# Another order of the engines' work in the prologue and the tail of a graph network's first half

**Trace summary.** The page is one execution under the profiler, slowest core; times in us unless marked ns, Lnnn a source line. Parts: engine busy times, 40 slices in busy tenths (PEclk is TensorE's granted clock), DMA queues, the critical chain, the costliest instruction groups (busy, mean ns, idle before and its releaser), DMA issues.

```text
span 651.0 us, 9376 instructions
## 1 busy us (share of the span) xinstructions
PE 623.1 (96%) x3551; PEld 527.9 (81%) x3551; DVE 535.8 (82%) x511; ACT 413.9 (64%) x338; POOL 7.6 (1%) x17
## 2 busy tenths in 40 slices
PE   6888999999899999999999999999999999999897
PEld 4677888888767888888888888888888887996564
DVE  5996799997888888888888888888888885676774
ACT  5655677776657677677767777767776771361463
POOL 1000000000000000000000000000000000000000
PEclk9999999999999999999999999999999999999999
DMA  8992988897865999999999999999999995574000
GB/s 348 415 427 104 387 348 347 356 369 304 345 255 206 377 372 363 344 378 360 365 348 372 372 370 338 369 382 350 359 364 376 359 376 202 191 251 186 0 2 26
DMA packets 22495, 201.21 MB, mean 309 GB/s; under 512 B 2757, under 2 KB 3141, under 8 KB 7882
## 3 DMA queue, kind: packets, MB, share of 16 engines
q1 hardware_dynamic: 22474, 200.93, 79.6%
HBM read 200.52 MB, written 0.39 MB: 309 GB/s over the span
## 4 chain that ended last, share of the span: by engine, by line
PE 74%; DVE 13%; ACT 7%; issue 3%; DMA 2%; POOL 0%; SPq 0%; ACTq 0%
PE ps L1223 19%; PE ps L1225 19%; PE ps L1224 19%; ACT whi L453 5%; DVE wlo L756 4%; DVE wlo L814 3%; PE ps L1537 3%; DMA raw<-stream_d 2%; PE ps L1331 2%; PE ps L1472 2%; PE ps L1644 1%; PE ps L1652 1%; PE ps L1661 1%; PE ps L1403 1%; PE ps L1278 1%
## 5 line engine op out<-in xcount | busy, mean ns | idle before, releaser
L756 DVE TENSOR_TENSOR wlo<-raw,whi 128x3072 fp32r<-128x3072 f32 (+2 forms) x107 | 347.7, 3251 | 52.1 <-ACT whi L453 51.4
L453 ACT ACTIVATE whi<-raw 128x3072 fp32r<-128x3072 f32 (+2 forms) x107 | 287.5, 2688 | 58.5 <-PE ps L1225 58.5
L1223 PE MATMUL ps<-whi,xTh 128*128 128x512 f32 (+2 forms) x470 | 184.3, 392 | 5.6 <-DVE wlo L756 1.7
L1224 PE MATMUL ps<-wlo,xTh 128*128 128x512 f32 (+2 forms) x470 | 178.8, 380 | 0.0
L1225 PE MATMUL ps<-whi,xTl 128*128 128x512 f32 (+2 forms) x470 | 178.6, 380 | 0.0
L1223 PEld LDWEIGHTS ps<-whi,xTh 128*128 128x128 f32 x470 | 88.7, 189 | 24.0 <-DVE wlo L814 3.8
L1225 PEld LDWEIGHTS ps<-whi,xTl 128*128 128x128 f32 x470 | 88.7, 189 | 18.2
L1223 PE MATMUL ps<-whi,oTh 128*128 128x384 f32 x292 | 99.6, 341 | 2.9 <-DVE oTl L930 2.0
L1224 PEld LDWEIGHTS ps<-wlo,xTh 128*128 128x128 f32 x470 | 88.6, 188 | 16.1
L1224 PE MATMUL ps<-wlo,oTh 128*128 128x384 f32 x292 | 98.1, 336 | 0.0
L1225 PE MATMUL ps<-whi,oTl 128*128 128x384 f32 x292 | 98.1, 336 | 0.0
(11 more groups left out here) (278 smaller groups left out, 516.6 us busy)
## 6 DMA issues: line engine op xcount, KB each, us to landing
raw<-stream_d SPq DMA_DIRECT2D x111, 1536.0 KB, 8.4
raw<-stream_d SPq DMA_DIRECT2D x18, 768.0 KB, 12.2
hTs<-rows_d SPq DMA_DIRECT2D x4, 384.0 KB, 11.1
gqm<-rows_d SPq DMA_DIRECT2D x4, 384.0 KB, 11.6
raw<-stream_d SPq DMA_DIRECT2D x1, 1472.5 KB, 6.1
raw<-stream_d SPq DMA_DIRECT2D x1, 1280.0 KB, 7.2
pa<-rows_d SPq DMA_DIRECT2D x3, 384.0 KB, 12.4
gz<-rows_d SPq DMA_DIRECT2D x3, 384.0 KB, 12.7
```

Of the source, the lines that this page charges most:

```text
L453: nc.scalar.activation(whi[:, k % S, 0:n], raw[:, k % R, 0:n], ACT.Copy).then_inc(hi_ready, 1)
L756: V.tensor_tensor(wlo[:, k % S, 0:n], raw[:, k % R, 0:n], whi[:, k % S, 0:n].bitcast(F32), ALU.subtract).then_inc(lo_ready, 1)
L1223: mm(out, sh, wh, start=first, stop=False, skip_group_check=shared)
L1224: mm(out, sh, wl, start=False, stop=False, skip_group_check=shared)
```

**Old kernel.**

- time, median of 3 runs: 652.84 us (651.49 to 653.31)
- the profiled execution, its own time: 652.79 us
- its span in the profile: 651.0 us
- PE busy: 623.1 us (96%)
- DVE busy: 535.8 us (82%)
- ACT busy: 413.9 us (64%)
- DMA, mean over the span: 309 GB/s

**Computes.**

```python
def gat_conv(x, src, dst, W, a_src, a_dst, b, heads, out_ch):
    n = x.shape[0]
    h = (x @ W).reshape(n, heads, out_ch)
    alpha_src = jnp.einsum('nhc,hc->nh', h, a_src)
    alpha_dst = jnp.einsum('nhc,hc->nh', h, a_dst)
    e = jax.nn.leaky_relu(alpha_src[src] + alpha_dst[dst], NEG_SLOPE)
    m = jax.ops.segment_max(e, dst, num_segments=n)
    p = jnp.exp(e - m[dst])
    denom = jax.ops.segment_sum(p, dst, num_segments=n)
    alpha = p / denom[dst]
    msg = h[src] * alpha[:, :, None]
    return jax.ops.segment_sum(msg, dst, num_segments=n).reshape(n, heads * out_ch) + b

def mix(x, Wqkv, Wp, bp, w_q, w_k):
    q, k, v = ...                               # x @ Wqkv.T, 12 heads
    alpha = softmax(einsum('bhnc,hc->bhn', q, w_q) * SCALE)
    global_q = einsum('bhn,bhnc->bhc', alpha, q)
    p = global_q[:, :, None, :] * k
    beta = softmax(einsum('bhnc,hc->bhn', p, w_k) * SCALE)
    global_k = einsum('bhn,bhnc->bhc', beta, k)
    u = global_k[:, :, None, :] * v
    return u_flat @ Wp.T + bp + q_flat

xn = layernorm(x)
x = x + gat_conv(elu(gat_conv(xn, ...)), ...) + mix(xn)      # the stages that the change touches
x = x + moe_ffn(layernorm(x))                                # 8 routed experts and a shared one
...                                                          # the second layer
```

**Change tried.** The input x is loaded in two halves and chunk 0 in three pieces of 1,024 columns, which ACT and DVE convert one by one and PE uses two blocks at a time. ACT converts chunk 9 before it copies head 0's transpose, converts chunk 7 in halves around a copy, splits chunk 10, and converts chunk 30 before the eighth head's `o_hi`. DVE takes the low parts of chunks 2, 3, 5, 7, 9 and 29 in halves with the small operations of the softmaxes between them, subtracts chunk 4 before it takes the edge counts, and does half of chunk 32 before the residual sum and half after the layer norm. PE puts small steps between the two halves of chunks 5 and 7, moves the bias matmuls from the end of the tail to the wait for chunk 28, changes some counts of `keep_busy` (dummy matmuls), and starts chunks 32 and 33 on their first halves.

```diff
@@ -60,7 +60,9 @@
 SPREAD = (5, 4, 7)
 WHOLE = 3 * D
-HALVED = (0, 1, 2, 3, 5, 7)
+HALVED = (1, 2, 3, 5, 7)
+PIECE = 1024
+LO_HALVED = HALVED + (FFN0, FFN0 + 1)
 BLOCK = [(j, P * i) for j, n in enumerate((4, 2, 4, 2, 4)) for i in range(n)] + [(1, 0), (1, P)]
@@ -183,8 +185,11 @@
         lo_ready = sem("lo_ready")
         used = sem("used")
-        x_in = sem("x_in")
+        x_in = [sem("x_in_first"), sem("x_in_second")]
         first_in = {c: sem(f"first_in{c}") for c in HALVED}
+        pieces_in = [sem("pieces_in0"), sem("pieces_in1")]
+        pieces_hi = sem("pieces_hi")
+        pieces_lo = sem("pieces_lo")
         first_hi = sem("first_hi")
         first_lo = sem("first_lo")
@@ -337,8 +342,11 @@
                 sp.dma_start(raw[:, c % R, a:SLOT], stream_d[c, :, a:SLOT]).then_inc(landed[c % R], 16)
 ...
-            sp.dma_start(xres[:], x_d).then_inc(x_in, 16)
-            load_halves(0)
+            for half in range(2):
+                sp.dma_start(xres[:, half * HALF:(half + 1) * HALF], x_d[:, half * HALF:(half + 1) * HALF]).then_inc(x_in[half], 16)
+            for i in range(3):
+                sp.dma_start(raw[:, 0, i * PIECE:(i + 1) * PIECE], stream_d[0, :, i * PIECE:(i + 1) * PIECE]).then_inc(
+                    pieces_in[i] if i < 2 else landed[0], 16)
             load_halves(1)
             sp.dma_start(edg[:, 0:16].bitcast(I32), src_d).then_inc(edges_in, 16)
@@ -533,9 +541,19 @@
                 hi_half(c, 1)
 ...
-            hi_half(0, 0)
+            def hi_piece(i):
+
+                if i < 2:
+                    act.wait_ge(pieces_in[i], 16)
+                else:
+                    act.wait_ge(landed[0], 16)
+                a = slice(i * PIECE, (i + 1) * PIECE)
+                copy(whi[:, 0, a], raw[:, 0, a], pieces_hi if i < 2 else hi_ready)
+
+            hi_piece(0)
             xT_hi(1)
-            hi_half(0, 1)
+            hi_piece(1)
+            hi_piece(2)
             hi_halves(1)
             hi_halves(2)
@@ -544,25 +562,28 @@
             qkv_copy(2, 2)
             hi_halves(5)
+            qkv_copy(3, 3)
             mix_softmax(2)
-            qkv_copy(3, 3)
             his(6)
+            hi_half(7, 0)
+            qkv_copy(4, 7)
             act.wait_ge(mix_pe, 2)
             copy(mixa, ps[:, 5, 256:268], mix_act)
-            qkv_copy(4, 7)
-            hi_halves(7)
+            hi_half(7, 1)
             h_copy(0, 0, 0, used, 6)
             his(8)
             h_copy(0, 0, 1, used, 7)
+            his(9)
             hT_copy(0)
             mix_softmax(6)
-            his(9)
             act.wait_ge(mix_pe, 5)
             copy(mixa, ps[:, 5, 256:268], mix_act)
             h_copy(1, 1, 0, used, 8)
+            act.wait_ge(landed[10 % R], landed_at(10))
+            nc.scalar.activation(whi[:, 10 % S, halves2[0]], raw[:, 10 % R, halves2[0]], ACT.Copy)
             soft_exp(1)
-            his(10)
             h_copy(1, 1, 1, used, 9)
+            copy(whi[:, 10 % S, halves2[1]], raw[:, 10 % R, halves2[1]], hi_ready)
             AT_copy(1)
             hT_copy(1)
@@ -597,8 +618,8 @@
             his(29)
             elu_exp(8)
+            his(30)
             o_hi(8, 1, o6_used)
-            his(30)
             his(31)
             act.wait_ge(g_out, 1)
@@ -802,14 +823,24 @@
                                 xres[:].rearrange("p (a n) -> p a n", a=2), ALU.add).then_inc(bias_added, 1)
 ...
-            dve.wait_ge(x_in, 16)
+            dve.wait_ge(x_in[0], 16)
             stats_half(0)
+            dve.wait_ge(x_in[1], 16)
             link(stats_half(1))
             layernorm(1)
 ...
+            def lo_part(c, half):
+
+                dve.wait_ge(hi_ready, c + 1)
+                a = slice(half * (SLOT // 2), (half + 1) * (SLOT // 2))
+                return V.tensor_tensor(wlo[:, c % S, a], raw[:, c % R, a], whi[:, c % S, a].bitcast(F32), ALU.subtract)
+
             def lo_half(c, half):
 ...
-                dve.wait_ge(hi_ready if half else first_hi, c + 1 if half else HALVED.index(c) + 1)
+                if c in HALVED and not half:
+                    dve.wait_ge(first_hi, HALVED.index(c) + 1)
+                else:
+                    dve.wait_ge(hi_ready, c + 1)
                 a = slice(half * (SLOT // 2), (half + 1) * (SLOT // 2))
                 V.tensor_tensor(wlo[:, c % S, a], raw[:, c % R, a], whi[:, c % S, a].bitcast(F32),
@@ -819,19 +850,32 @@
                 lo_half(c, 1)
 ...
-            lo_half(0, 0)
+            def lo_piece(i):
+
+                if i < 2:
+                    dve.wait_ge(pieces_hi, i + 1)
+                else:
+                    dve.wait_ge(hi_ready, 1)
+                a = slice(i * PIECE, (i + 1) * PIECE)
+                V.tensor_tensor(wlo[:, 0, a], raw[:, 0, a], whi[:, 0, a].bitcast(F32),
+                                ALU.subtract).then_inc(pieces_lo if i < 2 else lo_ready, 1)
+
+            lo_piece(0)
             xT_lo(1)
-            lo_half(0, 1)
+            lo_piece(1)
+            lo_piece(2)
             lo_halves(1)
+            lo_half(2, 0)
             dve.wait_ge(edges_in, 32)
             dve.wait_ge(consts, 4)
 ...
             for i in range(2):
                 V.tensor_tensor(soh[i], *onehot_of(8 * i), ALU.is_equal).then_inc(onehots, 1)
-            lo_halves(2)
+            lo_half(2, 1)
+            lo_half(3, 0)
             for i in range(2):
                 V.tensor_tensor(doh[i], *onehot_of(16 + 8 * i), ALU.is_equal).then_inc(onehots, 1)
-            lo_halves(3)
+            lo_half(3, 1)
 ...
             def head_scores():
@@ -861,23 +905,27 @@
             link(V.tensor_tensor(xn[:], qkv[:, 0:D], pa[:, 0:D], ALU.mult))
             head_scores()
+            los(4)
             dve.wait_ge(count_out, 1)
             V.tensor_tensor(cnt[:], ps[:, 4, 0:P], ident[:], ALU.add).then_inc(cnt_ready, 1)
+            mix_max(1)
+            lo_half(5, 0)
             dve.wait_ge(cnt_ready, 1)
-            los(4)
-            mix_max(1)
             mix_norm(1)
-            lo_halves(5)
+            lo_half(5, 1)
             link(mix_weigh(2, qkv[:, 0:D]))
             dve.wait_ge(wk_in, 16)
             V.tensor_tensor(xn[:], xn[:], wkb, ALU.mult).then_inc(mix_dve, 1)
             los(6)
-            lo_halves(7)
+            lo_half(7, 0)
             dve.wait_ge(qkv_copied, 4)
             dve.wait_ge(mix_pe, 3)
             link(V.tensor_tensor(halves(xn[:]), ps[:, 5:7, 0:HALF], halves(qkv[:, D:2 * D]), ALU.mult))
             head_scores()
+            lo_half(7, 1)
+            mix_max(4)
             los(8)
+            mix_norm(3)
             V.tensor_scalar(cneg[:], cnt[:], 0.5, BIG, ALU.is_lt, ALU.mult)
             dve.wait_ge(small_in, 16)
@@ -932,17 +980,16 @@
             V.memset(al[:, 2:3], 0.0).then_inc(row_free, 1)
             alpha_diag(0)
-            mix_max(4)
-            mix_norm(3)
-            los(9)
+            lo_part(9, 0)
             scores(1, ps[:, 4, P:2 * P], zt1, al[:, 1:2])
             mix_weigh(4, qkv[:, D:2 * D]).then_inc(mix_dve, 1)
             weights(1, zt1)
-            los(10)
+            lo_part(9, 1).then_inc(lo_ready, 1)
             dve.wait_ge(mix_pe, 6)
             dve.wait_ge(qkv_copied, 5)
             V.tensor_tensor(halves(qkv[:, 2 * D:3 * D]), ps[:, 5:7, 0:HALF], halves(qkv[:, 2 * D:3 * D]),
                             ALU.mult).then_inc(mix_dve, 1)
+            los(10)
             elu(1)
             o_lo(1, split=False)
@@ -980,8 +1027,9 @@
                             xTh[:].rearrange("p b n -> p (b n)")[:, 512:768].bitcast(F32), ALU.subtract).then_inc(mix_dve, 1)
             los(28)
-            los(29)
+            lo_part(29, 0)
             elu(8)
+            lo_part(29, 1).then_inc(lo_ready, 1)
             o_lo(8)
             los(30)
@@ -1001,12 +1049,13 @@
             scores(9, ps[:, 4, P:2 * P], zt1, al[:, 1:2])
             weights(9, zt1)
-            los(32)
+            lo_half(FFN0, 0)
 ...
             residual(0, F_out, 1)
             layernorm(2)
             xT_lo(2)
-            los(33)
+            lo_half(FFN0, 1)
+            lo_halves(FFN0 + 1)
             los(34)
@@ -1248,12 +1297,19 @@
                     ins.then_inc(xT_out, 1)
 ...
-            def halves_up(c, n, bank, ln=0):
+            def halves_up(c, n, bank, ln=0, between=None):
 ...
                 for t in range(KD):
-                    if c in HALVED and t == 0:
-                        pe.wait_ge(first_lo, HALVED.index(c) + 1)
-                    elif t == 0 or c in HALVED and t == 3:
+                    if c == 0:
+                        if t in (0, 2):
+                            pe.wait_ge(pieces_lo, 1 + t // 2)
+                        elif t == 4:
+                            ready(0)
+                    elif t == 0:
+                        pe.wait_ge(first_lo, LO_HALVED.index(c) + 1)
+                    elif t == 3:
+                        if between:
+                            between()
```

(21 more changed lines are left out.)

**Predicted.** The loops were taken as bound by PE, the prologue by one chain through ACT and DVE whose losses the loops never win back. The terms 0.5 + 3.0 + 1.5 = 5.0 us led from 652.84 to 647.8 us, between 645.0 and 650.6.

**After the run.** The edit hardly moved the run time (-0.24%).

The changed kernel takes 650.74 us (median of 10 runs, 648.65 to 653.6) against 652.27 us (10 runs, 650.97 to 653.31): a ratio of 0.9976, 95% interval 0.9966 to 0.9986. It is 1.5 us faster where 5.0 us were forecast, and lies just outside the forecast range.

What follows compares the result with a forecast made beforehand.

Steps and rivals of the forecast that it cites:

- A faster prologue: Prologue, before the loops: an earlier start and filled DVE gaps cut time off the end, 0.5 us plus 3.0 us.
- 0.5 at the start: Chunk 0: smaller pieces bring DVE's first low part about 0.6 us sooner; the next chunk's arrival limits this, 0.5 us counted.
- 3.0 from DVE's gaps: Later prologue: early chunk 9 and DVE's halves fill idle time of 5.41 us; some stays as wait, 3.0 us counted.
- four gaps: DVE idle in the prologue: 0.83 us before edge counts, 0.85 inside chunk 7, 2.20 for chunk 9, 1.53 for chunk 10.
- A faster tail: Tail: chunk 29's halves and the earlier chunk 30 shorten two waits of 2.47 us in all, 1.5 us counted.
- the two waits that it named: Tail: PE waits 1.56 us for the eighth head's low part, and DVE 0.91 us for chunk 31.
- chunk 32's halves: Tail: half of chunk 32's 3.35 us behind the layer norm starts the residual sum sooner; nothing counted.
- The strongest way to the other side: Prologue: chunk 9 before head 0's copy delays scores by 2.20 us or more, tail keeps waits: 653.5 us; chance of slower 0.04.

Runs made afterwards that it cites:

- the tail's part alone: The kernel before with only the change's hunks from chunk 27 on put in, and nothing of the prologue's: 651.71 us (12 runs), ratio 0.9994.
- the prologue's part alone: The changed kernel with every hunk behind the loop over the heads undone, from chunk 27 on as in the kernel before: 649.48 us, ratio 0.9957.
- four dummies elsewhere: The changed kernel with four dummy matmuls of the kernel before put back just ahead of the loop over the heads: 649.15 us (11 runs), ratio 0.996.

**Why the prediction was wrong.**

The forecast was 5.0 us less; 1.5 us less were measured. The main cause is that the tail's part of the change, forecast at 1.5 us, brings nothing that can be measured: it lets PE run ahead of ACT and DVE into a wait of 2.87 us at the first feed-forward step (0.77 us in the kernel before), and behind the wait PE's clock falls from 2.4 to 1.2 GHz for half of the next chunk, which takes 5.84 us instead of 4.30. With the tail's part alone the kernel took 0.9994 times the kernel before (0.9979 to 1.0009). With the prologue's part alone it took 2.8 us less, with both 1.5 us less.

*A faster prologue, 3.5 us in the sum (0.5 at the start, 3.0 from DVE's gaps).* With the prologue's part alone the kernel took 0.9957 times the kernel before, 2.8 us less. The total is near, but partly by luck, since its terms miss in both directions. The 0.5 us at the start can't be found: DVE reaches the mixer's first product at 28.54 us, 28.28 in the kernel before, and in a second execution of the old prologue (the kernel with the tail's part alone) at 26.53. Of the four gaps added up to 5.41 us, two (0.83 and 0.85 us) were pieces of the chain called "issue", in which DVE was at work. The other two, 2.20 and 1.53 us, are gone, and so are three waits that the forecast left out (twice 0.52 us for the softmaxes, 0.47 us ahead of the loop); 0.84 and 0.21 us came new. So from the mixer's first product to the loop DVE's idle time fell from 5.24 to 1.05 us: 4.2 us, where 3.0 were counted. The forecast put the clock at nothing. In the traces it fell in both prologues, but not at the same price. In the kernel before it fell at 47 us, and behind this PE waited 2.23 us for DVE anyway, so that the fall cost nothing that shows. In the changed kernel it fell at 60 us, at the start of the loop over the heads, where PE has no such wait: the head start of 4.87 us (59.84 us for 64.71) was 2.93 us at the loop's end (154.88 us for 157.81), and a trace of the same instructions without this fall went from 59.62 to 153.12 us. The fall is in two of the four traces with the new prologue.

*A faster tail, 1.5 us.* This step failed: it booked what PE gains, and left out the wait for chunk 35 that comes next. Of the two waits that it named, PE's 1.56 us for the eighth head is gone, and DVE's for chunk 31 is still there (1.21 us for 0.91). PE gains 3.0 us in the tail, twice what was forecast (the head start grows from 2.93 to 5.96 us). About half of this comes from steps that the forecast didn't count: the bias matmuls (1.55 us) now run at 163.86 us, ahead of chunk 28, for which PE had waited 0.87 us, instead of at 185.14 us (the head start grows from 4.06 to 5.22 us at the place that they left), and the dummy matmuls ahead of chunk 32 are 8 instead of 14 (from 5.55 to 5.96 us). The forecast stopped at the engine that waited, and did not ask what PE would wait for next. Behind chunk 34 it needs chunk 35, and that is set by the router: DVE's low part of chunk 34, the router's maximum, ACT's exponential, a table load, the first silu, then the conversion. This chain came only 3.85 us earlier, PE 5.96 us, and the difference of 2.1 us was waited off. The forecast had said of chunk 32's halves that DVE has the same work to do before the router, and counted nothing for them; the same sentence held for the rest of the tail.

*The clock behind the wait, not in the forecast.* At chunk 35 the changed kernel was still 3.86 us ahead, which is 2.9 from the prologue and 0.9 from the tail. The fall of the clock behind the wait took another 1.54 us, and at the last step of the feed-forward loop the head start was 2.3 us. With 24 dummy matmuls put one chunk ahead, the wait shrank to 0.24 us, the granted clock stayed at 1.00 and the kernel took 0.9936 times the kernel before (0.9918 to 0.9954), 4.2 us less. That is about 2.7 us better than the changed kernel. The fall at chunk 35 explains 1.5 us of it: two traces that start the chunk at the same time (204.43 and 204.38 us), with the dummies and without, are 1.5 us apart at the last step of the feed-forward loop. The rest lies within the noise of the two intervals. Three traces have a wait of 2.9 us there (the changed kernel, the tail's part alone, and the changed kernel with four dummies elsewhere), and all three have the fall within 2 us of its end; three have one below 0.8 us (the kernel before, the prologue's part alone, and the dummies one chunk ahead), and none has it. The Trainium skill (TensorE: Matmul & The Clock Gate, What's actually happening) states that this clock has two levels and that it goes by how busy TensorE has been; the traces agree here, with 512-column matmuls 0.23 us apart in the chunks behind a short wait and 0.43 us apart in part of those behind a long one.

*The strongest way to the other side* was that ACT's earlier conversion of chunk 9 would delay head 0's transposed copy and with it the scores. The copy did come later (46.37 us for 44.66), but PE had the first half of chunk 7 to do meanwhile (44.67 to 47.0 us) and waited 0.28 us for it. It cost nothing that shows.

*What stays open:* 2.3 us at the end of the feed-forward loop of one trace became 1.5 us in the medians. Falls of the clock in code that the change leaves alone differ between executions (at 610 to 620 us the granted clock was 0.66 in the changed kernel's trace, 1.00 in that of the kernel before and in the one with the tail alone). Over whole runs the mean granted clock is nearly the same, 0.9938 in ten runs of the changed kernel and 0.9946 in 26 of the kernel before, so more falls in all don't explain it; where they fell in the runs without a trace isn't known.

**What to carry to other kernels.**

Time that is cut ahead of a join counts only by the engine that reaches the join last: before a gain on PE is booked, follow what PE needs next, and when the slowest engine delivers it. And a wait of PE has two prices, its length and the slower matmuls behind it; where the wait can't be taken away, dummy matmuls ahead of it can take away the second price, here 1.5 us. Also, a gap in the chain that ended last is idle time only if the engine's own timeline shows a gap there.

**What the runs showed of the hardware that was not expected.**

A single wait of 2.87 us, between stretches in which PE was busy without a pause, was enough for the clock to fall: the third matmul behind it started the next one after 0.43 us instead of 0.23, and the fall was over some 3 us later. The clock can also fall where PE's rows show no idle time to speak of: at 59.84 us of the changed kernel, with no gap above 0.3 us in the 12 us before, behind twelve matmuls with two columns (1.45 us) and four with four columns. The same instructions kept the full clock in another execution (59.62 us, with the dummies ahead of chunk 35).

What the clock costs a kernel differs with the place. In the ten runs of the changed kernel the time follows the run's mean granted clock: 648.65 us at 0.997, 649.39 to 650.95 at 0.995 (five runs), 651.39 to 651.71 at 0.992 (three), 653.6 at 0.990. In 26 runs of the kernel before it does not: 651.14 to 653.34 us at 0.997 (nine runs), 651.27 to 654.5 at 0.992 (eight). That the old prologue's waits hide its falls, as at 47 us, may be the reason, and is not shown. The Trainium skill (TensorE: Matmul & The Clock Gate, What's actually happening) calls the number of slow matmuls at a kernel's start run-variable; here the falls in the middle of a kernel vary between executions, too.
